# Gate and up matmuls of an expert layer issued alternately into two PSUM banks

**Profiler page.** The page is one execution under the profiler, slowest core; times in us unless marked ns, Lnnn a source line. Parts: engine busy times, 40 slices in busy tenths (PEclk is TensorE's granted clock), DMA queues, the critical chain, the costliest instruction groups (busy, mean ns, idle before and its releaser), DMA issues.

```text
span 2177.3 us, 60086 instructions
## 1 busy us (share of the span) xinstructions
PE 2127.9 (98%) x18674; PEld 2030.5 (93%) x18674; DVE 1808.0 (83%) x5497; ACT 1347.9 (62%) x5244; POOL 781.5 (36%) x1179
## 2 busy tenths in 40 slices
PE   4999999999999999999999999999999999999997
PEld 4899999999999999999999999999999999999997
DVE  5788888888888888888888888888888888888775
ACT  4566755567655567655667555666556676556672
POOL 3243333343332333332433333433333333333323
PEclk9999999999999999999999999999999999999998
DMA  6201111101111001111001111001111011110000
GB/s 170 56 17 28 37 37 37 32 13 29 37 37 33 22 18 37 37 37 32 20 21 37 37 37 32 16 25 37 37 37 27 15 32 37 37 34 27 12 21 11
DMA packets 60804, 72.27 MB, mean 33 GB/s; under 512 B 14820, under 2 KB 46820, under 8 KB 60760
## 3 DMA queue, kind: packets, MB, share of 16 engines
q1 hardware_dynamic: 51544, 63.02, 10.6%
q0 software_dynamic: 9216, 8.69, 1.7%
HBM read 28.78 MB, written 8.55 MB: 17 GB/s over the span
## 4 chain that ended last, share of the span: by engine, by line
PE 95%; issue 1%; DMA 1%; ACT 1%; POOL 1%; DVE 0%; SPq 0%; POOLq 0%; DVEq 0%; ACTq 0%
PE ps L498 28%; PE ps L426 14%; PE ps L516 14%; PE ps L429 8%; PE ps L449 7%; PE ps L457 7%; PE ps L474 7%; PE ps L533 5%; PE ps L534 2%; PE ps L389 2%; ACT p L650 1%; PE ps L371 1%; DMA h<-in_x_dram,idx 1%; PE ps L364 0%; DMA qk<-in_L_ffn_router_w_dram 0%
## 5 line engine op out<-in xcount | busy, mean ns | idle before, releaser
L1217 POOL TENSOR_TENSOR h_lo<-th,h_hi 128x348 fp32r<-128x348 f32 x384 | 355.9, 945 | 463.8 <-ACT h_hi L669 462.8
L498 PE MATMUL ps<-yT,w_hi 128*128 128x348 f32 x1536 | 495.6, 323 | 0.0
L650 ACT ACTIVATE p<-ps,nmx 87x87 f32<-87x87 f32 x1536 | 489.4, 337 | 8.2 <-DVE nmx L889 6.8
L498 PE MATMUL ps<-yT,w_rest 128*128 128x348 f32 x1536 | 369.7, 322 | 0.0
L516 PE MATMUL ps<-w_down,h_hi 128*116 128x384 f32 x1152 | 329.2, 351 | 0.0
L650 ACT ACTIVATION_READ_ACCUMULATOR p<-ps,nmx 87x1 f32 x1536 | 322.4, 210 | 0.0
L498 PEld LDWEIGHTS ps<-yT,w_hi 128*128 128x128 f32 x1536 | 291.7, 190 | 0.0
L498 PE MATMUL ps<-yT,w_lo 128*128 128x348 f32 x768 | 277.0, 361 | 6.4 <-DVE th L911 4.4
L1158 POOL DMA_INDIRECT h<-in_x_dram,idx x96 | 126.8, 1321 | 427.6 <-issue 398.1
L498 PEld LDWEIGHTS ps<-yT,w_rest 128*128 128x128 f32 x1536 | 269.5, 189 | 0.0
L638 ACT ACTIVATE qk<-ps 128x348 f32<-128x348 f32 x288 | 132.5, 460 | 183.5 <-PE ps L426 183.4
(11 more groups left out here) (135 smaller groups left out, 4889.7 us busy)
## 6 DMA issues: line engine op xcount, KB each, us to landing
v<-vt SPq DMA_DIRECT2D x64, 240.0 KB
xt<-in_x_dram SPq DMA_DIRECT2D x32, 336.0 KB
v<-vt SPq DMA_DIRECT2D x64, 144.0 KB
out_dram<-acc SPq DMA_DIRECT2D x32, 252.0 KB
v<-vt SPq DMA_DIRECT2D x64, 48.0 KB
v<-vt SPq DMA_DIRECT2D x64, 39.0 KB
v<-vt SPq DMA_DIRECT2D x64, 30.0 KB
h<-in_x_dram,idx POOLq DMA_INDIRECT x96
```

Source lines behind the costliest of these rows:

```text
L498: last = mm(dst, w[:, c0:c0 + 128], yT[:, xk, :], start=(k == 0), stop=(k == 4))
L650: af(p[:, u % 2, b, :], ps[0:KEEP, u % 2, b * KEEP:(b + 1) * KEEP], ACT.Exp, scale=-1.0, bias=nmx[:, u // 2 % 2, u % 2, b:b + 1], accum_ou ...
L1217: q.tensor_tensor(h_lo[:, c, :], th[:, c % 4, :], h_hi[:, c, :].bitcast(F32), ALU.subtract).then_inc(S["h_los"], 1)
```

**Old kernel.**

- time, median of three runs: 2177.84 us (2176.71 to 2179.14)
- the profiled execution, time and span: 2179.03 us, 2177.3 us
- TensorE busy: 2127.9 us (98%)
- VectorE busy: 1808.0 us (83%)
- ScalarE busy: 1347.9 us (62%)
- chain of waits: TensorE in all, gate and up matmuls: 95%, 28%
- granted TensorE clock: 0.995

**Computes.**

```python
def _expert(x, gw, uw, dw):
    return jax.nn.silu(x @ gw) * (x @ uw) @ dw
shared_out = _expert(x, shared_gate, shared_up, shared_down)
...
g = jnp.einsum('bsh,ehi->ebsi', x, routed_gate)
u = jnp.einsum('bsh,ehi->ebsi', x, routed_up)
h = jax.nn.silu(g) * u
out_e = jnp.einsum('ebsi,eih->ebsh', h, routed_down)
combined = jnp.einsum('ebsh,bse->bsh', out_e, combine_w)
return shared_out + combined
```

**Change tried.** The five terms of a chunk's gate and up chains are issued in turn: gate term 0, up term 0, gate term 1, and so on, each with its own weights, into the same two banks as before. The gate signals after the ninth matmul, the up after the tenth. For the first two chunks of a step both waits on copies stand ahead of the first matmul.

```diff
-                for up in range(2):
-                    if c < 2 and projected:
-                        m = NPR - 1 - (NPR - 1 - 2 * c - up) % 4
-                        copied(pe, g + 1, m)
-                    dst = bank(GU0 + 2 * (c % 2) + up, 128, TOK)
-                    c0 = 3 * INNER + e * 2 * I + up * I + 128 * ic
-                    for k, (w, xk) in enumerate(TERMS):
-                        last = mm(dst, w[:, c0:c0 + 128], yT[:, xk, :], start=(k == 0), stop=(k == 4))
-                    last.then_inc(S["up_pe" if up else "gate_pe"], 1)
+                if c < 2 and projected:
+                    copied(pe, g + 1, NPR - 1 - (NPR - 1 - 2 * c) % 4)
+                    copied(pe, g + 1, NPR - 1 - (NPR - 2 - 2 * c) % 4)
+                for k, (w, xk) in enumerate(TERMS):
+                    for up in range(2):
+                        c0 = 3 * INNER + e * 2 * I + up * I + 128 * ic
+                        last = mm(bank(GU0 + 2 * (c % 2) + up, 128, TOK), w[:, c0:c0 + 128], yT[:, xk, :], start=(k == 0),
+                                  stop=(k == 4))
+                        if k == 4:
+                            last.then_inc(S["up_pe" if up else "gate_pe"], 1)
```

**Effect.** New time over old: 1.0073, so slower.

The changed kernel takes 2194.55 us (median of four runs, 2192.38 to 2198.4) against 2178.23 us before; the ratio is 1.0073, with a 95% interval of 1.006 to 1.0085. That is 16.3 us more. The profiled execution of it has a span of 2196.7 us and a granted clock of 0.995, the same as before.

The account below looks back on a forecast made before the run. The prediction took TensorE to bound the kernel, busy for 98% of the span. 2177.8 us plus 12.5 for the moved wait plus 2 for the last group gave 2192 us, range 2185 to 2199 us.

Parts of the forecast that it names:

- Alternating the banks gains nothing: Gate and up matmuls: another bank is no quicker than the same one, starts 0.17 against 0.16 us apart; rate unchanged.
- The moved wait: First gate matmul of each of 31 groups with attention and experts: waits for projection 17's copy, 0.4 us idle, about 12.5 us.
- Nothing behind the wait gives the time back: TensorE after the moved wait: nothing behind it is idle enough to give back the 0.4 us per group.
- A gate that ends four matmuls later: Gate chain within the groups: ends 0.64 us later, mostly free, as ScalarE came to the tanh only after the ninth matmul.
- The last step, experts only: Last group, without attention: tanh, gating and product follow the pair's end, slightly exceeding the other pair's 1.6 us; 2 us in all.

**Why the prediction was right, and where two terms of it missed.**

The main cause: the change moved a wait for a ScalarE copy ahead of the first gate matmul of each of 31 steps (a step interleaves one group's attention with another's experts, whose gate and up matmuls go in 12 chunks of ten), and TensorE stands still until that copy is done. With these waits moved alone and the matmuls in their old order the kernel took 2191.82 us, 13.7 us more than before, and each step 0.41 us more. With the first chunk of a step in the old order and all others alternating it took 2178.68 us, against 2178.09 us before. With everything alternating and only the banks exchanged, so that the first chunk waits for older copies, it took 2181.1 us.

- Alternating the banks gains nothing. This step was read from starts 0.16 us apart in a bank and 0.17 us apart across a change of bank. It held: ten matmuls take 1.63 us alternating, 1.62 to 1.64 us in the old order, and with eleven of twelve chunks alternating the step took 65.63 us, as before. The Trainium skill ("Perfetto Trace Analysis", Optimizing Tensor Performance) advises independent groups to rotate through banks so that the evacuation of one overlaps the next group's matmuls. This case agrees: the old order started the gate 0.10 us after the start of the copy out of the up chain's bank, under it, and the change gave that overlap up.
- The moved wait was put at 0.4 us in each of 31 steps, 12.5 us. It held: 0.41 us a step, 12.7 us. The forecast start, 0.04 us after the copy's end, was measured at 0.05 us.
- Nothing behind the wait gives the time back. It held with the waits moved alone: the whole 0.41 us is in the length of the step.
- A gate that ends four matmuls later is mostly free within the steps. This was read from a chunk in mid-step, where ScalarE comes late, and it holds there. For the first chunk of a step it missed: the wait has already made the gate late, ScalarE stands idle for 0.39 us before the tanh, and the exponentials and the next scores are late with it. A step of the changed kernel takes 0.50 us more and the moved waits alone make 0.41 of it; the other 0.09 us is this, 2.8 us in 31 steps. Without the wait the late gate costs 0.05 us a step.
- The last step, experts only, was put at 2 us. The direction was right and the size was not: from its third chunk to TensorE's end, at the full clock in all, it took 27.19 us in the changed kernel against 26.25 us before, 0.94 us more (0.85 of it in the ten chunks left, 16.98 against 16.13 us up to the first down product), and 27.13 and 27.21 us in the other two kernels that alternate there. Over the whole step, from the end of the attention's last output matmul to the end, the two profiled executions differ by only 0.2 us (45.32 us before, 45.55 us after), because TensorE's matmuls ran at the lower clock level for longer before than after (the section on the hardware shows it).

So the sum, 2192 us, lies 2.6 us under the measured 2194.55 us, and that it lies so near is in part luck: two small terms were mis-sized in opposite directions, 2.8 us too little in the steps and 1.1 us too much in the last one. 31 steps of 0.50 us and 0.94 us in the last are 16.4 us, against 16.3 us between the medians.

**What to carry to other kernels.**

When matmul chains are interleaved and the waits of all their banks stand ahead of the first matmul, as here, the latest of them decides. So look up which bank was copied last before alternating, and give the first pair the banks whose copies are oldest; here that exchange alone won back 13.4 of 16.3 us. The later of the two waits could also stand behind the first gate matmul; by the distance of the starts, 0.16 us of the 0.41 us would then run under the copy, an estimate that no run here tried. On an engine that is busy all the time, as TensorE is here, a wait of 0.4 us in a step is paid in full, and what a delayed first result costs has to be read at that place and not in a steady chunk, where its reader comes late anyway.

**What the runs showed of the hardware.**

The scores (64 rows, 87 columns) start 0.25 us behind a 348-column matmul even with nothing to wait for (1039.99 to 1040.24 with the waits moved alone), where the matmuls within a chunk start 0.16 us apart. Such a distance is not idle time that could absorb a delay.

The clock came back at different times in the last step, after much the same idle time (TensorE idle for 4.85 us ahead of its transposes in both). The kernel before, in windows of that step:

```profile
2139.90:2146.00 6.10, 5.84 (x21) 5.87 (x22) 2.00 (x6) 1.30 (x3) 0.20 (x1) 0.54 0.00 0
2146.00:2163.00 17.00, 17.00 (x109) 17.00 (x107) 10.94 (x22) 8.40 (x21) 11.12 (x23) 1.00 0.00 1
```

The changed kernel:

```profile
2159.10:2163.00 3.90, 3.68 (x13) 3.71 (x14) 0.61 (x4) 0.46 (x1) 0.00 (x0) 0.50 0.00 0
2163.00:2182.00 19.00, 18.93 (x115) 17.83 (x114) 11.44 (x24) 8.74 (x21) 10.66 (x22) 1.00 0.00 1
```

The granted clock is near half (the 1.2 GHz level) until 5.3 us after the first gate matmul in the one (2140.16 to about 2145.5) and until 3.8 us after it in the other (2159.32 to about 2163.1), before it is full. At the lower level the matmuls start 0.29 us apart, at the higher one 0.16, so each matmul more at the lower level costs 0.13 us. Up to the start of the third chunk the kernel before takes 0.72 us longer for it (13.89 and 13.17 us from the end of the attention's last output matmul), nearly as much as the 0.94 us that the change costs behind it.

In both traces two steps are also some 2 to 4 us longer than the others, the first of them at a granted clock of 0.98 instead of 1.00. This one in the kernel before, then in the changed kernel:

```profile
699.25:768.85 69.60, 67.37 (x583) 63.99 (x580) 56.48 (x172) 41.73 (x163) 24.09 (x36) 0.98 0.11 29
```

```profile
706.47:776.05 69.58, 67.54 (x582) 63.97 (x581) 56.07 (x172) 41.83 (x163) 24.14 (x36) 0.98 0.11 29
```

Such steps are left out when steps are compared; what causes them was not tried. The stretch ahead of the first step with experts, in which no gate or up matmul runs, also differs, 108.54 us before and 110.99 us after. So two profiled spans, here 2177.3 and 2196.7 us, do not give the price of the change by their difference; the medians and the steps do.
